# A Mamba block with a gated feed-forward: a new order of the work inside a group of sixteen states

### What is the reference?

```python
xz = jnp.einsum('bld,ed->bel', xn, W_in)
x, z = jnp.split(xz, 2, axis=1)
x = silu(causal_depthwise_conv(x, conv_w) + conv_b)        # four taps
dt_r, Bm, Cm = jnp.split(jnp.einsum('bdl,ed->ble', x, W_x), [32, 48], axis=-1)
delta = softplus(jnp.einsum('blr,dr->bdl', dt_r, W_dt) + dt_bias)
# for every channel d and state n, over the tokens t:
#   state = state * exp(delta * A[d, n]) + delta * x * Bm[t, n];   y += state * Cm[t, n]
y = (y + D * x) * silu(z)
s = (y @ H) @ W_out.T                                       # H: Hadamard matrix
g = silu(einsum('btd,rde->bte', xn, factors) / sqrt(8) + bias)
out = x_in + s * g
```

### What was edited?

The products with C that GpSimd makes go from steps 1, 4, 7, 10, 13 of a group to 2, 5, 8, 11, 14. Its five extra operations, which stood at steps 8.4 to 11.4, are spread from 8.9 to 14.3, with products between them. On TensorE the four matmuls of x come ahead of D times u at the turn of a group, and the transposes of a step's sum come a little later in the step. The two windows in which ScalarE has the table of silu, and most of what hangs on them (z, the dense products, taps, delta, the output), move later by a third of a step to one step; the residual's add and store by some five steps. The buffers into which the rows of x are loaded for the norm trade places, with the waits of their loads. No operation is added or removed. In the diff, a number is a time in the plan, in steps.

```diff
--- before.py
+++ after.py
@@ -32,7 +32,7 @@
 
 
 
-POOL_C = (1, 4, 7, 10, 13)
+POOL_C = (2, 5, 8, 11, 14)
 
 
 
@@ -40,13 +40,13 @@
 LN_SET, SILU_SET = "natural_log_exp_and_others", "silu_and_others"
 
 
-WINDOWS = (5.25, 14.25)
-FIRST_WINDOW = 2.25
+WINDOWS = (6.25, 15.25)
+FIRST_WINDOW = 3.25
 
 
 def norm_at(b, j):
 
-    return (-96 if b == 0 else -72 if b == 1 else -89.4) + .65 * j
+    return (-96 if b == 0 else -72 if b == 1 else -88.6) + .65 * j
 
 
 def x_at(b, i):
@@ -54,16 +54,16 @@
     if b == 0:
         return -88 + 8 * i
     if b == 1:
-        return (1.25, 7.75, 10, 17.25, 23.75, 26, 33.25, 39.5)[i] - PERIOD
-    return (-6 + (i + 1) // 2) * NS + (1.25 if i % 2 else 9.25 if i == 0 else 8)
+        return (.65, 8.7, 10.5, 16.65, 24.7, 26.5, 32.65, 40)[i] - PERIOD
+    return (-6 + (i + 1) // 2) * NS + (.65 if i % 2 else 9.75 if i == 0 else 8.6)
 
 
 def taps_at(b, i):
     if b == 0:
         return x_at(b, i) + 2.5
     if b == 1 and i in (1, 4, 7):
-        return x_at(b, i) + 2.25
-    return (x_at(b, i) // NS) * NS + (5.625 if x_at(b, i) % NS < 4 else 14.5)
+        return x_at(b, i) + 1.5
+    return (x_at(b, i) // NS) * NS + (6.625 if x_at(b, i) % NS < 4 else 15.6)
 
 
 def x_silu_at(b, i):
@@ -71,14 +71,14 @@
     if b == 0:
         return x_at(b, i) + 3.75
     first = (taps_at(b, i) // NS) * NS
-    return first + WINDOWS[1] if taps_at(b, i) - first < 14 else first + NS + WINDOWS[0]
+    return first + WINDOWS[1] if taps_at(b, i) - first < 15 else first + NS + WINDOWS[0]
 
 
 def z_at(b, i):
 
     if b == 0 and i < 4:
-        return (-5, -3, 2.75, 3)[i]
-    return (i // PAIR - 1) * NS + 2.875 if i % 2 else (i // PAIR - 2) * NS + 9.625
+        return (-5, -3, 3.5, 4)[i]
+    return (i // PAIR - 1) * NS + 3.2 if i % 2 else (i // PAIR - 2) * NS + 10.25
 
 
 def z_silu_at(b, i):
@@ -89,8 +89,8 @@
 
 def ffn_at(b, j):
     if b == 0:
-        return (11.25, NS + 3.75, NS + 11.25, 2 * NS + 3.75)[j]
-    return (j - 2) * NS + 11.25
+        return (12, NS + 4.5, NS + 12, 2 * NS + 4.5)[j]
+    return (j - 2) * NS + 12
 
 
 def ffn_silu_at(b, j):
@@ -98,20 +98,20 @@
     return first + (WINDOWS[0] if ffn_at(b, j) - first < 5 else WINDOWS[1])
 
 
-XP = -17
+XP = -15.9
 
 
 def dt_at(i):
 
-    return (i // PAIR - 1) * NS + (6.5, 7.25)[i % PAIR]
+    return (i // PAIR - 1) * NS + (7.1, 7.9)[i % PAIR]
 
 
 def out_at(j):
-    return PERIOD + j * NS + 4.25
+    return PERIOD + j * NS + 4.6
 
 
 def y_back_at(i):
-    return (i // PAIR + 1) * NS + (1.75, 2.6)[i % PAIR]
+    return (i // PAIR + 1) * NS + (2.2, 3)[i % PAIR]
 
 
 BEGIN, END = -112, PERIOD
@@ -207,7 +207,7 @@
         rs = sb("rs", [P, 2, 2])
         power = sb("power", [P, 1])
         had = hp[:, 0, 0, 0:P]
-        x_in = [side[1][:, :], side[0][:, :], yts[:, 0, :, :].rearrange("p a b -> p (a b)"),
+        x_in = [side[0][:, :], side[1][:, :], yts[:, 0, :, :].rearrange("p a b -> p (a b)"),
                 yts[:, 1, :, :].rearrange("p a b -> p (a b)")]
 
         src = [ps(f"src{i}", [P, TOK]) for i in range(3)]
@@ -353,7 +353,7 @@
             def front(b, now):
                 for i in range(DT):
                     for k in range(KT):
-                        if now == slot(x_at(b, i) + .4 * k):
+                        if now == slot(x_at(b, i) + .25 * k):
                             if k == 0:
                                 if i == 0:
                                     e.wait_ge(n_xnt.sem, n_xnt.upto(b, TT))
@@ -394,7 +394,7 @@
                 for i in range(DT):
                     t, p = i // PAIR, i % PAIR
 
-                    if now == slot(t * NS + (1.25, 1.3)[p]):
+                    if now == slot(t * NS + (1.6, 1.65)[p]):
                         e.wait_ge(n_du.sem, n_du.upto(b, i + 1))
                         if b > 0 or t > 0:
                             e.wait_ge(n_yts.sem, n_yts.upto(b, i - 1))
@@ -460,7 +460,7 @@
                                 e.matmul(px[:, :], ones, bias_sb, start=False, stop=True).then_inc(n_ffn.sem, 1)
                 for j in range(TT):
                     for i in range(DT):
-                        if now == slot(out_at(j) + .4 * i):
+                        if now == slot(out_at(j) + .38 * i):
                             if i == 0:
                                 if final(b):
                                     e.wait_ge(n_g.sem, n_g.upto(b, DT))
@@ -478,8 +478,8 @@
             e.wait_ge(p_ident, 16)
             for now in TIMES:
                 step, part = divmod(now, PARTS)
-                if part in (8, 10) and 0 <= step - 1 < STEPS and not pooled(step - 1):
-                    accumulate(step - 1, part // 2 - 4)
+                if part in (12, 14) and 0 <= step - 1 < STEPS and not pooled(step - 1):
+                    accumulate(step - 1, part // 2 - 6)
                 if part in (1, 3) and 0 <= step - 3 < STEPS and pooled(step - 3):
                     accumulate(step - 3, part // 2)
                 if now == slot(x_at(0, 0) - 1.5):
@@ -546,7 +546,7 @@
 
             def front(b, now):
                 for i in range(DT):
-                    if now == slot(x_at(b, i) + 1.9):
+                    if now == slot(x_at(b, i) + 1.3):
                         e.wait_ge(n_in.sem, n_in.upto(b, i + 1))
                         if b == 1 and i == 0:
                             e.wait_ge(p_fadd, FACTORS - 1)
@@ -591,7 +591,7 @@
                             e.wait_ge(n_dua.sem, n_dua.upto(b, i - 1))
                         e.activation(du[:, p, :], ug[:, ring(b, i), :], ACT.Identity, bias=0.0,
                                      scale=ch[:, 2, i:i + 1]).then_inc(n_du.sem, 1)
-                    if now == slot((t + 1) * NS + (.75, .85)[p]):
+                    if now == slot((t + 1) * NS + (1.1, 1.2)[p]):
                         done = b * PERIOD + (t + 1) * NS
                         e.wait_ge(n_accd, dves(done))
                         e.wait_ge(n_accp, pools(done))
@@ -669,7 +669,7 @@
 
             def front(b, now):
                 for i in range(DT):
-                    if now == slot(dt_at(i) + 1.9):
+                    if now == slot(dt_at(i) + (1.8, 2.7)[i % PAIR]):
                         e.wait_ge(n_ln.sem, n_ln.upto(b, i + 1))
                         e.tensor_tensor(delta[:, i % 4, :], delta[:, i % 4, :], sp[i % 2][:, :],
                                         ALU.add).then_inc(n_delta.sem, 1)
@@ -677,12 +677,12 @@
             def back(b, now):
                 for i in range(DT):
                     t, p, s = i // PAIR, i % PAIR, ring(b, i)
-                    if now == slot(t * NS + (-5.3, -4.6)[p]):
+                    if now == slot(t * NS + (-6.2, -2.5)[p]):
                         e.wait_ge(n_du.sem, n_du.upto(b, i + 1))
                         e.wait_ge(n_delta.sem, n_delta.upto(b, i + 1))
                         e.tensor_tensor(ug[:, s, :], ug[:, s, :], delta[:, i % 4, :], ALU.mult).then_inc(n_dtu.sem, 1)
                 for j in range(TT):
-                    if now == slot(out_at(j) + 4.25):
+                    if now == slot(out_at(j) + 9.7):
                         e.wait_ge(n_o.sem, n_o.upto(b, j + 1))
                         e.wait_ge(n_side[j % 2].sem, n_side[j % 2].upto(b, j // 2 + 1))
                         e.tensor_tensor(side[j % 2][:, :], side[j % 2][:, :], gf[:, (b * TT + j) % GF, :],
@@ -779,7 +779,7 @@
 
             def back(b, now):
                 for i in range(DT):
-                    if now == slot(y_back_at(i) + 1):
+                    if now == slot(y_back_at(i) + 1.15):
                         e.wait_ge(n_yturn.sem, n_yturn.upto(b, i + 1))
                         e.wait_ge(n_sz.sem, n_sz.upto(b, i + 1))
                         e.tensor_tensor(ug[:, ring(b, i), :], px[:, :], sz[:, (b * DT + i) % SZ, :],
@@ -835,7 +835,7 @@
 
             def norm(b, now):
                 for j in range(TT):
-                    if now == slot(norm_at(b, j) - (6.2, 5.9, 4.6, 4.3)[j]):
+                    if now == slot(norm_at(b, j) - (6.2, 3.8, 4.6, 4.3)[j]):
                         if b == 1 and j < 2:
                             e.wait_ge(n_xturn.sem, n_xturn.upto(0, TT))
                         elif b == 1:
@@ -843,7 +843,7 @@
                         elif b > 1 and j < 2:
 
                             if b > 2:
-                                e.wait_ge(n_store[1 - j].sem, n_store[1 - j].upto(b - 3, 1))
+                                e.wait_ge(n_store[j].sem, n_store[j].upto(b - 3, 1))
                             else:
                                 e.wait_ge(n_xturn.sem, n_xturn.upto(1, TT))
                         elif b > 1:
@@ -868,17 +868,17 @@
                         e.dma_start(w_zt[i % 2][:, :, :].rearrange("p a b -> p (a b)"),
                                     w_in[DT + i]).then_inc(n_wz[i % 2].sem, 16)
                 for j in range(TT):
-                    if now == slot(out_at(j) + 2.75):
+                    if now == slot(out_at(j) + 4.2):
                         r = j % 2
```

(6 more changed lines are left out.)

### What did one profiled run look like?

How to read it: one execution, slowest core, us unless ns; L and a number is a source line. 1 busy time by engine, 2 the same in 40 slices (tenths; PEclk the granted TensorE clock), 3 DMA queues, 4 the chain that set the end, 5 groups by cost and what they waited for, 6 DMA issues and landing times.

```text
span 4088.5 us, 45450 instructions
## 1 busy us (share of the span) xinstructions
PE 3345.1 (82%) x13712; PEld 2012.9 (49%) x13712; DVE 3628.7 (89%) x4313; ACT 2462.3 (60%) x3680; POOL 3592.1 (88%) x1756
## 2 busy tenths in 40 slices
PE   6878888878878888788888888888787887887777
PEld 2444454454554545545445454545455455454444
DVE  5989989988989889899899899989998898999896
ACT  4666656656656566566565665666665665655653
POOL 5989899898898888888898988989989889889996
PEclk8888888888989889898888888889898898988888
DMA  5445454554555555545545455555555555555453
GB/s 190 157 160 162 164 170 155 173 168 155 178 163 160 168 161 170 166 156 171 166 162 173 159 162 171 167 164 158 171 165 162 164 166 174 155 169 162 153 167 113
DMA packets 362790, 669.53 MB, mean 164 GB/s; under 512 B 40721, under 2 KB 41105, under 8 KB 361266
## 3 DMA queue, kind: packets, MB, share of 16 engines
q1 hardware_dynamic: 362546, 666.63, 50.4%
HBM read 648.64 MB, written 17.83 MB: 163 GB/s over the span
## 4 chain that ended last, share of the span: by engine, by line
PE 38%; DVE 20%; POOL 19%; issue 15%; DMA 4%; ACT 2%; SPq 0%; DVEq 0%; POOLq 0%; ACTq 0%
PE yt L331 10%; DVE src L732 10%; POOL dbu L652 10%; PE pf L366 8%; PE px L473 7%; PE pb L425 6%; POOL hp L659 5%; POOL ug L683 4%; DVE chd L741 4%; DVE ug L771 2%; DMA b_rep<-bc_dram 2%; DVE hp L732 2%; PE pf L389 2%; PE yt L402 2%; DMA c_rep<-bc_dram 1%
## 5 line engine op out<-in xcount | busy, mean ns | idle before, releaser
L652 POOL TENSOR_TENSOR dbu<-ug,b_rep 128x1024 f32<-128x1024 f32 x1024 | 2407.8, 2363 | 360.3 <-DVE hp L732 215.3
L509 ACT ACTIVATE src<-delta,a_sb 128x512 f32<-128x512 f32 x2048 | 1374.3, 688 | 1232.1 <-DVE chd L741 1092.2
L732 DVE TENSOR_TENSOR_SCAN src<-src,dbu 128x512 f32<-128x512 f32 x1408 | 1648.5, 1213 | 277.1 <-POOL dbu L652 188.9
L331 PEld LDWEIGHTS yt<-ident,chd 128*128 128x128 f32 x5632 | 788.3, 164 | 622.1 <-issue 386.6
L331 PE MATMUL yt<-ident,chd 128*128 128x128 f32 x5632 | 943.9, 315 | 172.9 <-DVE chd L741 172.9
L741 DVE TENSOR_TENSOR chd<-src,c_rep 128x512 f32<-128x512 f32 x1408 | 907.2, 674 | 0.0
L659 POOL TENSOR_TENSOR hp<-hp,c_rep 128x1024 f32<-128x1024 f32 x320 | 755.8, 2362 | 0.0
L732 DVE TENSOR_TENSOR_SCAN hp<-src,dbu 128x512 f32<-128x512 f32 x640 | 745.0, 1204 | 1.7 <-ACT src L509 1.4
L366 PE MATMUL pf<-xnt,w_xt 128*128 128x512 f32 x984 | 542.7, 670 | 46.4 <-issue 28.5
L331 PE MATMUL yt<-ident,hp 128*128 128x128 f32 x2560 | 408.8, 312 | 209.3 <-POOL hp L659 209.0
L331 PEld LDWEIGHTS yt<-ident,hp 128*128 128x128 f32 x2560 | 344.4, 161 | 391.9 <-POOL hp L659 272.0
(11 more groups left out here) (82 smaller groups left out, 2390.2 us busy)
## 6 DMA issues: line engine op xcount, KB each, us to landing
b_rep<-bc_dram SPq DMA_DIRECT2D x1024, 256.0 KB, 3.8
c_rep<-bc_dram SPq DMA_DIRECT2D x1024, 256.0 KB, 3.9
w_xt<-in_w_in SPq DMA_DIRECT2D x128, 256.0 KB, 3.9
w_zt<-in_w_in SPq DMA_DIRECT2D x128, 256.0 KB, 4.8
side<-in_x SPq DMA_DIRECT2D x96, 256.0 KB, 4.6
out<-side SPq DMA_DIRECT2D x64, 256.0 KB, 3.9
yts<-in_x SPq DMA_DIRECT2D x32, 256.0 KB, 4.0
ug<-in_factors SPq DMA_DIRECT2D x4, 1024.0 KB, 10.1
```

The costliest lines, as they stand in the source:

```text
L331: mm = e.matmul(yt[i][:, j, :], data[:, m % 3, i, j * P:(j + 1) * P], ident[:, :], is_transpose=True, start=False, stop=k % NS == NS - 1 a ...
L509: e.activation(src[q % 3][:, :], delta[:, tile % 4, :], ACT.Exp, bias=0.0, scale=a).then_inc(n_decay, 1)
L652: e.tensor_tensor(dbu[:, k % 3, :, :], ug[:, s:s + PAIR, :], b_rep[k % 3][:, None, :].broadcast_to([P, PAIR, TOK]), ALU.mult).then_inc(n_d ...
L732: e.tensor_tensor_scan(to, src[q % 3][:, :], dbu[:, k % 3, i, :], 0.0, ALU.mult, ALU.add).then_inc(n_scan, 1)
```

### What were the times without the change?

| | us |
|---|---|
| median of 3 runs (lowest, highest) | 4094.95 (4082.28, 4098.1) |
| profiled execution | 4090.27 |
| its span | 4088.5 |
| VectorE (DVE) busy | 3628.7 (89%) |
| GpSimd (POOL) busy | 3592.1 (88%) |
| TensorE (PE) busy | 3345.1 (82%), mean granted clock 0.867 |
| ScalarE (ACT) busy | 2462.3 (60%) |
| chain that ended last | PE 38%, DVE 20%, POOL 19%, issue 15% |

### What was predicted before the run?

The prediction took VectorE (busy 89% of the span) to bound the steady part, paying whenever GpSimd falls behind. It summed 4095 - 110 (products with B) - 40 (x filling TensorE's wait) + 70 (later gates, silu, add) = 4015 us, range 3945 to 4100.

### What happened to the run time?

New time over old: 1.0035, so close to no change.

| | before | changed |
|---|---|---|
| median, us | 4089.79 (20 runs) | 4104.0 (20 runs) |
| lowest, highest | 4082.28, 4098.1 | 4096.93, 4111.73 |
| ratio, 95% interval | | 1.0035 [1.0028, 1.0042] |
| span of the profiled execution, us | 4088.5 | 4102.9 |
| VectorE busy, us | 3628.7 | 3638.9 |

The account below looks back on a forecast made before the run.

Parts of the forecast that it names:

- The crowding of GpSimd: GpSimd, steps 8 to 11 of a group: 20.6 us of work delays VectorE's products with B; 110 of 188.9 us go.
- The five microseconds move to steps that have room: GpSimd, steps 8 to 11 of a group: work falls from 20.6 to 15.6 us, the rest going to roomier steps.
- I give back 70 us: Gates, silu and the residual add come later, with tighter margins: 70 us added to the time.
- x fills the wait, 40 us: TensorE: four matmuls of x fill its 151.6 us wait for the copy of yt; a quarter counted, 40 us.
- The named rival: Waits for products with B only move to the group's turn; ScalarE's gate waits 82 us: 4137 us; slower 0.19.

### Why was the prediction wrong?

**Main cause.** The change holds a real gain and spends all of it. Spreading GpSimd's five extra operations alone, on the kernel before, took the time from 4090.3 to 3945.6 us (ratio 0.9646, interval 0.9630 to 0.9662). Moving GpSimd's products with C one step later, on top of that, gave 105 us back (4050.3 us); all the rest of the change without the moves of C and x (later taps, windows of silu, z, dt, copies, D times u and output) gave 83 us back (4028.5 us). The first makes the turn of a group later. The second shows mostly inside the group: ScalarE's waits for matmuls of x and of dt rose from 195.6 to 429.2 us, and VectorE waits for the decays behind them. Together with the place of x they leave 4104.0 us, 14 us above the kernel before.

**The crowding of GpSimd: right, and worth more.** The prediction read from VectorE's 188.9 us of waiting for products with B that 110 us would go. With the extras alone that wait fell to 85.9 us, 103 us less, and the wait for the transposes of y, which the prediction did not name, from 80.6 to 40.5 us. VectorE's whole idle time fell by 136 us, from 459.8 to 323.8 us, and the kernel's time by 145 us.

**"The five microseconds move to steps that have room": this step failed.** GpSimd's load was not the trouble: with the products with C moved as well, VectorE's wait for products with B fell on, from 85.9 to 25.1 us. What failed is that the prediction asked for room alone. It counted products with C and extras alike, as load to be spread. Of the 5.0 us by which it saw steps 8 to 11 relieved, 2.4 us was a product with C that left them. An extra operation has steps to spare before anyone needs it; the last product with C of a group has none. Moved from step 13 to step 14 it ends the group's sum: transposes, the copy of yt, D times u and the transposes of y follow it in a chain. With the extras spread, the later products with C alone raised the copy's wait for transposes from 35.0 to 129.4 us and VectorE's wait for the transposes of y, at the turn, from 40.5 to 148.6 us. The chain was also slower in itself: D times u ran at TensorE's lower clock in 55 of 56 turns, against 21 with the extras alone, and from its start to the first transposes of y 6.1 us passed in place of 4.9. How much of the 105 us is the clock's was not separated.

**"I give back 70 us": mis-sized.** That term, for later gates, silu and residual add, came from no row; all parts besides the extras lost 158 us. In the changed kernel most of it shows as VectorE's wait for decays, 223.5 us against 86.4. At the turn ScalarE's copy stands ahead of the decays and waits, 204.6 us in all against 4.1. Of the 181 us of the wait for decays that fall in groups 5 to 60, 62 us stand behind this copy and 30 us behind the gate's wait for the residual add; before, none of its 73 us fell at the turn. The Trainium skill, "PSUM — Partial Sum Buffer", section "Engine vs sequencer instructions", says that the queues of ScalarE, VectorE and GpSimd are strict FIFO; the trace agrees: a decay starts at 2115.16, directly behind a copy that had waited 3.38 us.

**"x fills the wait, 40 us": no gain.** The prediction had the matmuls of x fill TensorE's wait for the copy of yt. With the extras spread and x ahead of D times u, that wait fell from 68.2 to 3.8 us, and the time went from 3945.6 to 3950.5 us. The wait moved to the transposes of y (18.4 to 90.5 us), which wait for VectorE: TensorE had slack, and filling one of its waits only lengthened the next. In the changed kernel the place of x does cost: there it stands ahead of the group's last transposes too and waits for the taps, 232.6 us. Put between the last transposes and D times u it takes the changed kernel to 4056.9 us, behind D times u to 4087.2 us. With x left there and the products with C put back, the changed kernel takes 4054.7 us.

**The named rival.** For a slower end the prediction named waits for products with B that move to the turn, and 82 us of ScalarE's gate waiting for the later residual add. The gate's wait came (128.3 us), but not its price: a seventh buffer for the gate took it away and the time stayed at 4102.0 us, and the copy then waited 246.1 in place of 204.6 us. The waits for products with B did not move to the turn; they halved.

**Where the 14 us lie.** They are not in the steady part. The first scans of group 5 and of group 61 start, before:

```profile
344.37 2.34 DVE L732 TENSOR_TENSOR_SCAN src<-src,dbu 128x512 f32<-128x512 f32 x2
...
3825.01 2.33 DVE L732 TENSOR_TENSOR_SCAN src<-src,dbu 128x512 f32<-128x512 f32 x2
```

and after the change:

```profile
368.31 2.33 DVE L732 TENSOR_TENSOR_SCAN src<-src,dbu 128x512 f32<-128x512 f32 x2
...
3836.66 1.23 DVE L732 TENSOR_TENSOR_SCAN src<-src,dbu 128x512 f32<-128x512 f32 x1
```

So in the profiled executions the changed kernel is 24 us late when the first four groups are done (with the extras alone, 3 us), 12 us faster over the next 56 groups (3468.35 against 3480.64 us), and loses 3 us in the last four and the end. With the extras alone these 56 groups take 3335.5 us: the 145 us are gained there, and the whole change gives 133 us of them back. What makes the first four groups slow was not tested.

**Open.** Which of the later slots (taps, windows, z, dt, copies, D times u, output) costs how much of the 83 us was not separated, nor was the last product with C from the other four, or TensorE's clock from the longer chain.

### What carries over to other kernels?

In a set of in-order queues, sort moved work by when its result is needed before counting it as load: work with slack can be spread for the full gain (145 us here), but the last item of a sum is on the turn's chain, and with it later all that hangs on it is late (105 us lost here by the run that moved it). A wait taken away is a gain only if no other engine's wait is right behind it: three waits of 68 to 233 us all but went here, and the time fell by 17 us at the most. When a change bundles several moves and comes out even, put each one alone on the best part, since a gain and its loss look like no effect.

### What did the runs show of the hardware?

TensorE's clock falls at the turn. In the changed kernel TensorE was busy 4.98 of the 12 us ahead of 2107, with the 4.96 us wait for the taps at their end; in the next 5 us the granted clock was 0.50 (1.2 GHz), and two matmuls of x of 128x512 took 2.08 us where two took 1.03 us at 2113.14 (columns: window, its length, busy us and instructions of each engine, granted clock, DMA share, GB/s):

```profile
2095.00:2107.00 12.00, 4.98 (x26) 3.62 (x24) 10.71 (x14) 5.98 (x10) 11.92 (x7) 0.69 0.49 170
2107.00:2112.00 5.00, 5.00 (x12) 3.00 (x13) 4.33 (x5) 3.02 (x4) 5.00 (x3) 0.50 0.08 25
2112.00:2117.00 5.00, 4.52 (x22) 2.75 (x21) 3.70 (x5) 2.32 (x5) 4.38 (x3) 0.89 0.90 276
```

So a wait of TensorE at the turn is paid again in the work behind it. The Trainium skill, "TensorE: Matmul & The Clock Gate", Part 1, says that an idle array falls to half its clock, 1.2 GHz, and returns to 2.4 GHz with activity; the trace agrees (0.50 behind the idle time, 0.89 five us later). Over the whole span the changed kernel's mean clock is no lower than before (0.89 and 0.867), and TensorE's busy time is the same (3341.7 and 3345.1 us), so the clock does not tell the changed kernel from the one before.

Between the runs on the spread extras it does. These are the transposes of D times u (ns: shortest, median, longest) with the extras alone, and with the later products with C on top:

```profile
L402 PE MATMUL yt<-ident,du x512: 272/299/448, 98.7 to 3863.1; 128*128 128x128 f32 x171
```
```profile
L402 PE MATMUL yt<-ident,du x512: 272/421/448, 97.2 to 3960.3; 128*128 128x128 f32 x171
```

In one turn with the later products with C, TensorE idled 4.42 us and then 2.25 us ahead of its last two sets of transposes into yt. The granted clock was then 0.50 (1.2 GHz) from 2067 to 2077 us, and the eight transposes of D times u took 1.94 us; in a turn with the extras alone in which the clock was back at 1.00 (2.4 GHz), eight took 1.12 us:

```profile
2026.33 1.12 PE L402 MATMUL yt<-ident,du 128*128 128x128 f32 x8 [0.77 <-ACT yts L605]
```

In the kernel before, 36 of the 56 turns ran D times u at the lower clock. The span's mean granted clock went from 0.867 to 0.896 with the extras alone, and TensorE's busy time from 3345.1 to 3238.6 us. Whether the clock is a cause or a result of the 145 us was not tested.
